# Idle products of TensorE in the fill of a three-block decoder layer: eleven ahead of the values, in place of fourteen ahead of the scores

## What was changed

The idle products move from the place between the values and the scores to the place ahead of the values, and there are eleven of them. Besides, the choices of experts wait for two more semaphores, both counted up by VectorE itself: that the counts (`d_seen`) and the places (`d_pose`) of the pair before are written.

```diff
@@ -794,9 +794,9 @@
                     keep_busy(2)
                 turn_x2(b(-8), M0, (d_B, b(-6)), (e_o, b(-7)))
                 context(b(-5), M2, (e_vh, b(-6)))
+                if isinstance(u, int) and u == 1:
+                    keep_busy(11)
                 values(b(-2), M1, (d_z2, b(-7)), (d_ql, p(0)))
-                if isinstance(u, int) and u == 1:
-                    keep_busy(14)
                 scores(b(-2), 0)
                 turn(b(-3), 2)
                 turn_cross(b(-6), M0, (e_x2T, b(-8)), (d_B, b(-6)))
@@ -1302,7 +1302,7 @@
             def choices(p):
                 if not p.live:
                     return
-                ready(dve, (d_kmax, p), (s_cum, p.back(1)))
+                ready(dve, (d_kmax, p), (s_cum, p.back(1)), (d_seen, p.back(1), 2), (d_pose, p.back(1)))
                 dve.tensor_tensor(oh[:, :, :], rev,
                                   kmax[:, :].rearrange("p (s o) -> p s o", o=1).broadcast_to([S, 2, E]),
                                   ALU.is_equal).then_inc(d_oh, 1)
```

## What the kernel has to compute

```python
q = x @ W_q
k = x @ W_k
v = x @ W_v
latent_kv = (k + v) @ W_down_kv
k_rec = (latent_kv @ W_up_k).reshape(b, s, H, HD).transpose(0, 2, 1, 3)
v_rec = (latent_kv @ W_up_v).reshape(b, s, H, HD).transpose(0, 2, 1, 3)
...
scores = jnp.einsum('bhqd,bhkd->bhqk', qh, k_rec) / math.sqrt(d)
scores = scores * decay[None, None, :, :]
attn = jax.nn.softmax(scores, axis=-1)
```

## Where the time went without the edit

| what | value |
| --- | --- |
| time, median of three (lowest, highest) | 606.72 us (605.49, 606.85) |
| the profiled execution's own time | 605.82 us |
| its span | 604.0 us |
| PE busy | 557.8 us, 92% |
| DVE busy | 471.9 us, 78% |
| ACT busy | 395.4 us, 65% |
| POOL busy | 325.7 us, 54% |

### Its profile

How to read it: one execution, slowest core, us unless ns; L and a number is a source line. 1 busy time by engine, 2 the same in 40 slices (tenths; PEclk the granted TensorE clock), 3 DMA queues, 4 the chain that set the end, 5 groups by cost and what they waited for, 6 DMA issues and landing times. The chain is left out here.

```text
span 604.0 us, 18569 instructions
## 1 busy us (share of the span) xinstructions
PE 557.8 (92%) x4856; PEld 498.5 (83%) x4856; DVE 471.9 (78%) x2239; ACT 395.4 (65%) x1089; POOL 325.7 (54%) x557
## 2 busy tenths in 40 slices
PE   4578999999999999999999997778999999999992
PEld 4457888888888888888888875668999999999992
DVE  3187999999999999999999983416777777687782
ACT  1054888898889889888889985416545545545530
POOL 2044455766677676667767764430336536536534
PEclk9798999999999999999999997689999999999997
DMA  7727777666655755665575433129677877877820
GB/s 209 220 73 192 216 209 220 163 175 189 167 152 166 198 157 168 188 169 154 162 200 158 121 106 132 34 71 282 190 231 242 270 230 230 260 245 225 275 78 22
DMA packets 90393, 108.00 MB, mean 179 GB/s; under 512 B 14111, under 2 KB 78420, under 8 KB 90351
## 3 DMA queue, kind: packets, MB, share of 16 engines
q1 hardware_dynamic: 82832, 99.32, 56.5%
q0 software_dynamic: 4096, 5.81, 3.1%
q10 hardware_dynamic: 3422, 2.39, 1.5%
HBM read 81.97 MB, written 26.32 MB: 179 GB/s over the span
## 5 line engine op out<-in xcount | busy, mean ns | idle before, releaser
L1598 POOL TENSOR_TENSOR space<-space,mx 100x400 f32<-100x400 f32 x128 | 107.9, 855 | 68.4 <-DVE mx L1210 65.3
L1210 DVE CUSTOM_DVE_ANT_0 space<-bank,cst 100x100 f32<-100x100 f32 x512 | 101.8, 256 | 16.5 <-PE bank L593 8.5
L846 PE MATMUL bank<-bxT,w 128*128 128x200 f32 x512 | 89.4, 333 | 2.1 <-ACT bxT L881 2.1
L846 PEld LDWEIGHTS bank<-bxT,w 128*128 128x128 f32 x512 | 86.1, 190 | 2.4 <-ACT bxT L881 2.4
L924 ACT ACTIVATE space<-space 100x400 f32<-100x400 f32 x128 | 68.7, 537 | 9.2 <-POOL space L1598 9.2
L868 PE MATMUL bank<-w2h,hh 128*100 128x256 f32 x256 | 72.8, 285 | 0.1
L868 PE MATMUL bank<-w2h,hl 128*100 128x256 f32 x256 | 71.8, 281 | 0.0
L868 PE MATMUL bank<-w2l,hh 128*100 128x256 f32 x256 | 71.7, 280 | 0.0
L1220 DVE TENSOR_REDUCE den<-space 100x4 f32<-100x400 f32 x128 | 71.3, 559 | 0.3
L881 ACT ACTIVATE pT<-bank 100x400 f32<-100x400 f32 x128 | 65.0, 508 | 8.6 <-PE bank L605 8.4
L605 PE MATMUL bank<-cst,space 100*100 100x100 f32 x512 | 63.0, 250 | 0.0
(11 more groups left out here) (151 smaller groups left out, 1510.0 us busy)
## 6 DMA issues: line engine op xcount, KB each, us to landing
w<-in_w SPq DMA_DIRECT2D x32, 1024.0 KB, 8.0
cT<-in_ctxT SPq DMA_DIRECT2D x32, 361.0 KB, 4.1
keys_d<-khl SPq DMA_DIRECT2D x64, 100.0 KB
kM<-keys_d SPq DMA_DIRECT2D x64, 100.0 KB, 2.9
queries_d<-qhl SPq DMA_DIRECT2D x60, 100.0 KB, 2.0
qS<-queries_d SPq DMA_DIRECT2D x30, 200.0 KB, 3.1
slots<-empty SPq DMA_DIRECT2D x5, 650.0 KB, 4.3
space<-slots SPq DMA_DIRECT2D x16, 203.1 KB
```

Source lines behind the costliest of these rows:

```text
L846: i = mm(psH[q][:, (j % 2) * CAP:(j % 2 + 1) * CAP], w1[:, r, c, j * P:(j + 1) * P], bxT[:, r, c, :], start=c == 0, stop=c == DC - 1)
L1210: i = dve.tensor_tensor_reduce(sc[:, h, :], psS[g % 2][0:S, j * S:(j + 1) * S], dec, 1.0, -3.0e38, ALU.mult, ALU.max, mx[:, h:h + 1])
L1598: pool.tensor_tensor(quad, quad, mx[:, g * HQ:(g + 1) * HQ].rearrange("p (h o) -> p h o", o=1).broadcast_to([S, HQ, S]), ALU.subtract).the ...
```

## Measured

The edit saved 1.0% of the run time.

The changed kernel took 599.93 us in the median of four runs (596.89 to 602.60), the kernel before 606.57 us in four (605.49 to 606.85). The ratio is 0.9899, with a 95% interval of 0.9869 to 0.9928, that is 4.4 to 7.9 us less.

The account below looks back on a forecast made before the run. It took the fill, 18.3 to 32 us, as bound by waiting for the first batch's keys and queries, and the kernel from 60 us on by TensorE; 606.7 - 6.1 + 0.4 = 601.0 us, range 599.2 to 604.4 us.

Parts of the forecast that it names:

- The main cause: Fill, turn 1: the first scores wait for the fourteen idle products (7.43 us), not for data; they start 6.1 us earlier.
- the scores then wait for data: Batch 0's first scores: keys land by about 25.8 us, so the scores start at about 25.7 us, not 31.80 us.
- One reading: Fill before the change, 18.3 to 32 us: every engine waits for the first batch's keys and queries through DRAM.
- the products ahead of the values are free: TensorE's wait ahead of the values: eleven idle products take 5.8 us from 18.3 us, ending at 24.1 us inside it.
- The step on the clock: Idle stretch of the fill: the clock holds there, but sparse work behind lacks a dense stretch just ahead; costs 0.4 us.
- the strongest way to the other side: Sparse scores and turns to 47 us: half clock spends the head start, two waits slow VectorE; about 607 us, no own chance.
- move all that follows: From the first scores on: starting them earlier moves everything behind; the gain is 6.1 us.
- The waits of the choices: Choices of experts: the two new waits name VectorE results that are long there; they cost nothing on the path.
- The rival account: TensorE ahead of the values: being busy, and so at full clock, brings the gain; from the experiments, no size or chance predicted.

## Review

### Why the prediction was right, and where its sum was off

**The main cause held.** The gain is that idle products of TensorE no longer stand between batch 0's values and its first scores. In the traces these scores started at 31.80 us before and at 26.33 us after, 5.47 us earlier. With all idle products of this turn deleted, and none put ahead of the values, the kernel took 600.22 us against 606.37 us; with the eleven moved ahead and nothing else changed it took 600.15 us; the full change took 599.93 us. Deleting is as good as moving, so it is the removal from the path that pays. This rests on the times: the one traced execution with the products deleted was the slowest of its four (605.87 us; the others took 597.56 to 600.77 us). In it the first scores started at 26.63 us, but only 2.38 us were gained at the queries of pair 3, behind a longer wait at the scores of batch 2 and at half clock.

**That the scores then wait for data was right.** The prediction had the keys of batch 0 in by 25.8 us and the scores at 25.7 us, 6.1 us earlier. They started at 26.33 us behind a wait of 1.44 us for the keys. The keys were issued 0.3 us later in that execution, and took longer to land (a median of 3.7 us, in place of 3.4). With the move alone the scores started at 25.85 us. One reading was loose: it was said that before the change every engine waited for this data from 18.3 to 32 us, but from 24.7 to 31.8 us TensorE ran the idle products.

**That the products ahead of the values are free was right.** They were to take 5.8 us and end inside TensorE's wait for VectorE. They took 4.91 us and ended 1.13 us before the values; the 5.8 us were too long because the mean that they came from holds products at half clock. Even fourteen of them cost nothing: 598.81 us, with the first scores at 25.81 us.

**The step on the clock was off.** The prediction let the clock hold and took back 0.4 us. The clock held over the values (1.00 from 22 to 27 us), as it said. But then the granted clock was at half from 27 to 37 us, and the way from the first scores to the weighing of batch 0's values took 12.07 us in place of 9.58 us, 2.5 us more. So part of what the prediction gave as the strongest way to the other side, a head start spent at half clock, did happen. With three more idle products between values and scores, which fill the wait for keys, the same way took 9.60 us at full clock. So here the idle time just ahead of the scores brought the clock down. The sparse scores and turns can do it too, but later: with fourteen products ahead of the scores and eleven or fourteen more ahead of the values, the clock fell only at 38 us, and the way took 11.2 us. The Trainium skill ("TensorE: Matmul & The Clock Gate", Part 1) describes an idle state at half clock and a busy state at full clock, set by how busy TensorE has recently been; the traces agree on the two levels, with 0.50 and 1.00 and values between them in stretches that hold a change.

**What the sum left out made up for it in part.** The fill has a second stop, the scores of batch 2, whose keys also go through DRAM. TensorE waited 2.88 us there before and 2.02 us after. Work that runs late on TensorE ahead of this stop is partly hidden by the wait. And a long wait there has a price of its own behind it, as the clock falls again: up to the queries of pair 3 it then took 11.08 us before and 10.84 us after, but 10.04 us in the trace of the move alone, whose wait was 1.07 us. So a head start at the first scores does not simply move all that follows, as the prediction had it. In the trace of after, of 5.47 us, 3.88 us were left at batch 2's scores and 4.12 us at the queries of pair 3, and that difference stood, within 0.1 us, until 308 us. In the trace of the move alone it went 5.95 us at the first scores, 2.81 us lost to the clock, 1.81 us back at the wait and 1.04 us behind it, which leaves 6.0 us. The medians of the times show 6.6 us for the change and 6.2 us for the move alone. The sum of the prediction, 5.7 us, came out near them because an undersized price of the clock and a term that was missing went opposite ways; that they nearly cancel is luck.

**The waits of the choices cost nothing that the times can tell,** as forecast. Alone they gave 605.79 us, against 605.16 us for the kernel before on the same chip, and a ratio of 1.0004 (0.9978 to 1.0030).

**The range was wide enough for the median, and needed to be.** The four executions of the changed kernel lie between 596.9 and 602.6 us, and two of them (596.89 and 598.49 us) are below the range of 599.2 to 604.4 us. In the slowest, the profiled one, the idle products ahead of the experts ran largely at half clock (32 instructions in 9.93 us; in the trace of before they took 4.55 and 2.83 us around a wait of 1.62 us), and 0.5 us of the lead was lost there. What made the other three faster no trace shows.

**What stays open.** The rival account, that TensorE's being busy ahead of the values is what pays, is not empty. With products ahead and fourteen still behind, the kernel was faster too: ratio 0.9910 (0.9881 to 0.9939) with eleven ahead, which can't be told from the 0.9899 of the change, and 0.9947 (0.9923 to 0.9972) with fourteen, although the first scores started only 1.1 and 1.3 us earlier. Those came from the clock: at full clock the fourteen products behind took 6.21 us, and 7.43 us where it started at half. The rest of this gain lies at batch 2's keys: TensorE did not wait for them, and behind them it took 10.2 us at full clock, in place of 11.1 us. With eleven products in both places the ratio was 0.9939 (0.9909 to 0.9969), and with eleven behind alone 0.9961 (0.9944 to 0.9977), so that pair shows no gain of the products ahead. The write of batch 2's keys and the first read back lay 3.4 to 3.5 us apart in the three kernels with products in both places, and 4.6 to 5.3 us apart in the three with products behind alone. But the kernels with few or none behind show 3.5 to 5.2 us, so whether the place of the products causes this or chance does is not shown. The two ways don't add up: once none are behind, the products ahead gain nothing that the times can tell.

### What to carry to other kernels

Idle products that keep the clock up belong in front of a wait that another engine ends, where here they cost nothing (600.15 us with eleven, 598.81 us with fourteen), and not between that wait and the next useful product (606.4 us). Time the kernel without them too: here deleting them gave what moving them gave. See whether the product behind them has idle time in front, and if it has none, they are what it waits for. Price the clock after such a move as well, since the idle time they covered may now stand elsewhere. A lead in the fill is kept through turns that are all alike (within 0.2 us from pair 3's queries to 308 us, in ten traces against that of before), but each later stop for data takes its share or hides a loss, and the end of the pipeline can lose it: with the products deleted, a lead of 2.4 us at 306 us was gone at the end.

### What the runs showed that was not expected

- After the clock had fallen, TensorE was busy for 8.79 of the 10 us from 27 to 37 us, and the granted clock stayed at half. With three more idle products ahead of the first scores it was busy for only 7.30 of these 10 us, and the clock stayed full. The busy share alone does not tell which of the two it will be.
- The same trip through DRAM, with the same transfers, took from 3.4 to 5.3 us from the first write to the first read issued, over eleven traces. With the waits and the clock that hang on it, the end of the fill differs between executions by more than some of the edits moved it: with eleven ahead and none behind, pair 3's queries came at 54.34 us in one trace (a trip of 5.00 us) and at 52.44 us in the other (4.53 us).
